# Expert weights through the adjacency's ring of raw tiles, in four loads, with a new order of the work

### What is the reference?

```python
def _L0_gnn_ref(user_feat, item_feat, adj, W_item, b_item, W_user, b_user):
    h = item_feat @ W_item.T + b_item
    b = user_feat @ W_user.T + b_user
    return relu(adj @ h + b)

def _L0_ffn_ref(x, Wg, bg, bias, W1, b1, W2, b2):          # 8 experts of 256, top 2
    topk_vals, topk_idx = top_k(x @ Wg + bg + bias, 2)
    combine = (one_hot(topk_idx, 8) * softmax(topk_vals)[..., None]).sum(axis=1)
    h = relu(einsum('td,edh->teh', x, W1) + b1)
    y = einsum('teh,ehd->ted', h, W2) + b2
    return einsum('ted,te->td', y, combine)

x = x + _L0_gnn_ref(layernorm(x), item_feat, adj, W_item, b_item, W_user, b_user)
x = x + _L0_ffn_ref(layernorm(x), Wg, bg, bias, W1, b1, W2, b2)
```

### What does the change do?

The two weight tensors are stacked into one, so that one load of 512 KB brings a quarter of W1 and the same quarter of W2. The four loads take places in the adjacency's ring of six, ahead of chunks 14, 17, 20 and 23 (chunks 0 to 19 are block 0). ScalarE copies and GpSimd subtracts a whole load in one instruction. All four folds go to the bank `y`; the first one now waits until all of h is made. The waits that tied the weights to the buffers of x go. All tables of slots are new.

```diff
-W_PIECES = 8
+W_PIECES = 4
+
+W_BEFORE = [14, 17, 20, 23]
+PLACE_OF_CHUNK = [c + sum(first <= c for first in W_BEFORE) for c in range(CH)]
+PLACE_OF_W = [first + i for i, first in enumerate(W_BEFORE)]
+PLACES = CH + W_PIECES
...
-LOAD_ITEM = [-22, -9, -9, -8, -8, -8, -8, -7, -4, 10, 10, 10, 10, 20, 29, 36, 42, 42, 42, 48]
+LOAD_ITEM = [-24, -24, -3, 5, 5, 5, 5, 5, 5, 9, 18, 28, 28, 28, 50, 50, 50, 55, 55, 55]
...
-H_MADE = [-23, -23, -23, -23, -23, -21, -6, -5, 10, 13, 24, 25, 26, 28, 31, 32, 45, 54, 54, 60]
+H_MADE = [-20, -20, -19, -19, -19, -19, -10, 12, 13, 16, 18, 18, 20, 20, 22, 41, 41, 41, 44, 48]
...
-W_LOAD = [11, 30, 41, 78, 79, 115, 115, 132]
-W_SPLIT = [17, 28, 31, 77, 90, 114, 114, 129]
-W_LOW = [68, 68, 75, 79, 82, 91, 94, 114]
-FOLD = [31, 94, 111, 132]
-B2_FIRST = 81
-B2_LAST = 127
+W_SPLIT = [35, 46, 60, 62]
+W_LOW = [-23, -19, -13, -11]
+FOLD = [51, 52, 71, 78]
+B2_LAST = 87
...
-        w_raw = [x1T[:, 1, :], xT_sb[:, :]] * (W_PIECES // 2)
+        w_raw = [raw[:, p % RING, :].rearrange("p (k n) -> p k n", k=2) for p in PLACE_OF_W]
...
+        def wait_for_place(engine, p):
+
+            if p >= RING and p - RING in PLACE_OF_W:
+                engine.wait_ge(w_lo_made, PLACE_OF_W.index(p - RING) + 1)
+                engine.wait_ge(w_folded, PLACE_OF_W.index(p - RING) + 1)
+            elif p >= RING:
+                engine.wait_ge(*adj_low_of(PLACE_OF_CHUNK.index(p - RING)))
...
             def load_w(i):
-                if i == 0:
-
-                    sp.wait_ge(select_made, 1)
-                if i == 3:
-
-                    sp.wait_ge(x1_ready, 1)
-                if i >= 2:
-
-                    sp.wait_ge(w_lo_made, i - 1)
-                if i >= 2 and i % 2 == 1:
-                    sp.wait_ge(w_folded, i // 2)
-                sp.dma_start(w_raw[i], (w1, w2)[i % 2][i // 2]).then_inc(w_loaded[i], 16)
+                wait_for_place(sp, PLACE_OF_W[i])
+                sp.dma_start(raw[:, PLACE_OF_W[i] % RING, :], w[i]).then_inc(raw_loaded[PLACE_OF_W[i] % RING], 16)
...
             def fold(j):
 
-                i = 2 * j + 1
-                pe.wait_ge(w_loaded[i], 16)
+                pe.wait_ge(*loaded(PLACE_OF_W[j]))
                 if j == 0:
                     pe.wait_ge(fold_ready, 1)
-                if j == 1:
 
                     pe.wait_ge(h_lo_made, GROUPS)
...
                     if s == TURN_LN[b]:
-                        if b == 0:
-
-                            pe.wait_ge(b2_steps, 1)
-                        else:
+                        if b > 0:
...
                 if b > 0:
 
                     act.wait_ge(x1_ready, b)
-                if b < 2:
-
-                    act.wait_ge(w_lo_made, (2, W_PIECES)[b])
-                    act.wait_ge(w_folded, (1, W_PIECES // 2)[b])
...
             def w_hi_part(i):
-                act.wait_ge(w_loaded[i], 16)
-                copy((w1_hi, w2_hi)[i % 2][:, quarter(i // 2)], w_raw[i]).then_inc(w_hi_made, 1)
+                act.wait_ge(*loaded(PLACE_OF_W[i]))
+                copy(w_hi[:, :, quarter(i)], w_raw[i]).then_inc(w_hi_made, 1)
...
-                pool.tensor_tensor((w1_lo, w2_lo)[i % 2][:, quarter(i // 2)], w_raw[i],
-                                   (w1_hi, w2_hi)[i % 2][:, quarter(i // 2)], ALU.subtract).then_inc(w_lo_made, 1)
+                pool.tensor_tensor(w_lo[:, :, quarter(i)], w_raw[i], w_hi[:, :, quarter(i)],
+                                   ALU.subtract).then_inc(w_lo_made, 1)
...
                 if b == 1:
 
-                    dve.wait_ge(w_lo_made, W_PIECES)
+                    dve.wait_ge(select_made, 1)
...
-            def b2_first():
-
-                dve.wait_ge(b2_loaded, 16)
-                dve.wait_ge(w_folded, 1)
-                dve.tensor_tensor(b2_raw, turn_b[0:CR, 0:D], b2_raw, ALU.add).then_inc(b2_steps, 1)
```

More of the change, by code:

```diff
@@ L75 @@
 X_AFTER = (0, 1)
-LOAD_ITEM = [-22, -9, -9, -8, -8, -8, -8, -7, -4, 10, 10, 10, 10, 20, 29, 36, 42, 42, 42, 48]
-LOAD_ADJ = [-24, -23, 4, 8, 8, 8, 8, 14, 14, 14, 27, 27, 27, 27, 39, 56, 56, 56, 56, 56, 56, 56, 56, 56, 56,
[4 rows of a table removed]
-LOAD_X_FIRST = 6
-LOAD_SMALLS = -22
-H_MADE = [-23, -23, -23, -23, -23, -21, -6, -5, 10, 13, 24, 25, 26, 28, 31, 32, 45, 54, 54, 60]
-H_FULL = [-24, -21, -21, -6, -4, -3, -2, 9, 14, 19, 20, 21, 21, 31, 44, 45, 49, 52, 57, 61]
-H_HIGH = [-23, -21, -19, -19, -15, -9, -8, 6, 6, 6, 16, 17, 22, 25, 35, 38, 45, 57, 57, 57]
@@ L87 @@
-H_LOW = [-8, -8, -5, -4, -1, 2, 12, 17, 19, 29, 29, 29, 31, 31, 49, 50, 50, 63, 64, 68]
-HI_AT = [-23, -14, -10, -9, -9, -7, -7, -5, 13, 19, 20, 27, 30, 33, 33, 46, 46, 46, 54, 57, 58, 58, 58, 63,
[4 rows of a table removed]
-LO_AT = [-2, -2, -2, -2, -2, -1, 7, 20, 29, 30, 43, 43, 45, 45, 45, 51, 51, 59, 62, 64, 65, 69, 73, 93, 93,
[4 rows of a table removed]
+LOAD_ITEM = [-24, -24, -3, 5, 5, 5, 5, 5, 5, 9, 18, 28, 28, 28, 50, 50, 50, 55, 55, 55]
+LOAD_ADJ = [-22, -21, -21, -3, 15, 16, 16, 24, 38, 52, 52, 52, 52, 52, 53, 78, 96, 96, 96, 96, 96, 96, 96, 96,
[4 rows of a table added]
@@ new lines @@
+LOAD_X_FIRST = -24
+LOAD_SMALLS = 17
+H_MADE = [-20, -20, -19, -19, -19, -19, -10, 12, 13, 16, 18, 18, 20, 20, 22, 41, 41, 41, 44, 48]
+H_FULL = [-24, -24, -24, -22, -15, -2, -2, 4, 7, 12, 17, 18, 18, 23, 33, 39, 42, 48, 55, 55]
+H_HIGH = [-24, -23, -23, -14, -14, 3, 3, 3, 11, 15, 15, 15, 23, 23, 33, 34, 35, 37, 44, 44]
+H_LOW = [-24, -23, -22, -15, -10, 6, 6, 8, 13, 13, 19, 19, 24, 28, 38, 53, 55, 56, 63, 63]
+HI_AT = [-24, -24, -21, -16, -14, -14, -10, 10, 16, 22, 28, 30, 30, 34, 37, 37, 51, 51, 51, 51, 61, 61, 62,
[4 rows of a table added]
@@ L98 @@
+LO_AT = [-24, -24, -24, -17, -2, 3, 7, 23, 26, 26, 34, 35, 38, 54, 63, 64, 69, 69, 69, 73, 74, 75, 75, 85, 85,
[4 rows of a table added]
 ADJ_AT = list(range(ADJ_SLOTS))
 ONE, TWO, TAIL_SLOT = TILES, 2 * TILES, 3 * TILES
[L101 to L133, removed]
@@ L134 @@
-W_LOAD = [11, 30, 41, 78, 79, 115, 115, 132]
-W_SPLIT = [17, 28, 31, 77, 90, 114, 114, 129]
-W_LOW = [68, 68, 75, 79, 82, 91, 94, 114]
-FOLD = [31, 94, 111, 132]
-B2_FIRST = 81
-B2_LAST = 127
+SMALLS = -1
+SMALLS_LOW = 46
+X_STATS_FIRST = -24
+LOAD_X = [None, 89, 177]
+TURN_XR = [12, 90, 186]
+X_BIAS = [-2, 95, 188]
+X_STATS = [None, 108, 184]
+X_ROOT = [None, 59, 182]
+X_SHIFT = [-19, 117, 189]
+X_NORM = [16, 131, 197]
+TURN_X = [31, 136, 208]
+XLN_LO = [71, 130, 230]
+USER = [78, 145, 224]
+X1 = [78, 157, 241]
@@ new lines @@
+TURN_X1 = [79, 161, 254]
+X1_SHIFT = [84, 167, 261]
+X1_NORM = [77, 160, 363]
+TURN_LN = [86, 170, 271]
+LN_LO = [102, 173, 279]
+GATE = [89, 174, 280]
+ROUTE_TOP = [95, 178, 307]
+ROUTE_EXP = [98, 183, 302]
+TURN_C = [97, 184, 341]
+SPREAD = [98, 189, 355]
+RESULT = [208, 429, 429]
+STORE = [287, 380, 380]
+X1_ROOT = [10, 168, 273]
+X1_MEAN = [83, 164, 258]
+LN_HI = [90, 175, 268]
+ROUTE_SHARE = [101, 180, 310]
+WGT_COPY = [102, 197, 342]
+COMB = [100, 186, 341]
+XLN_HI = [24, 144, 239]
+W_SPLIT = [35, 46, 60, 62]
@@ L141 @@
+W_LOW = [-23, -19, -13, -11]
+FOLD = [51, 52, 71, 78]
+B2_LAST = 87
 LAYER1 = [
[3 rows of a table removed]
[3 rows of a table added]
 ]
 WEIGH = [
[3 rows of a table removed]
[3 rows of a table added]
 ]
 SPLIT_HI = [
[3 rows of a table removed]
[3 rows of a table added]
 ]
 SPLIT_LO = [
[3 rows of a table removed]
[3 rows of a table added]
 ]
 LAYER2 = [
[3 rows of a table removed]
-]
-HIGH_BY_VECTOR = [(1, 2, 3, 8, 10, 11, 12), (4, 14, 15), (10,)]
-LOW_BY_VECTOR = [(), (0, 1, 3), (3, 5, 7, 10)]
[3 rows of a table added]
+]
+HIGH_BY_VECTOR = [(9, 11, 12), (2,), (5, 6, 7, 9)]
+LOW_BY_VECTOR = [(7, 11), (13,), (8, 12, 15)]
 SLOTS = TAIL_SLOT + 193
@@ L173, with build @@
 S_WI, S_BI, S_START = 0, 128, 256
-def build(nc, adjT, itemT, x, w1, w2, consts, selector, start, b2_rows, outT):
+def build(nc, adjT, itemT, x, w, consts, selector, start, b2_rows, outT):
     with ExitStack() as ctx:
@@ L190, in build @@
         h_lo = sb("h_lo", [P, TILES - 1, D], F32R)
[L191 to L194, removed]
+        w_hi = sb("w_hi", [P, 2, HC * P], F32R)
+        w_lo = sb("w_lo", [P, 2, HC * P], F32R)
+        w1_hi, w2_hi = w_hi[:, 0, :], w_hi[:, 1, :]
+        w1_lo, w2_lo = w_lo[:, 0, :], w_lo[:, 1, :]
         cst = sb("cst", [P, C_END])
@@ L275, in build @@
         item_loaded = [sem(f"item_loaded{i}") for i in range(ITEMS)]
-        w_loaded = [sem(f"w_loaded{i}") for i in range(W_PIECES)]
         select_made = sem("select_made")
@@ L388, in adj_low_of, with loaded @@
             return (lo_by_pool, by_pool) if c in ADJ_LOW_BY_POOL else (lo_ready, c + 1 - by_pool)
+        def wait_for_place(engine, p):
[4 more added lines that the diff above has]
+                engine.wait_ge(*adj_low_of(PLACE_OF_CHUNK.index(p - RING)))
+        def loaded(p):
+            return raw_loaded[p % RING], 16 * (p // RING + 1)
         def high_of(b, k):
@@ L413, in load_adj @@
                 w = WIDTHS[b]
[L414 to L418, removed]
+                p = PLACE_OF_CHUNK[c]
+                wait_for_place(sp, p)
```

(68 more changed lines are left out.)

### What does the profiler show before the change?

How to read it: one execution, slowest core, us unless ns; L and a number is a source line. 1 busy time by engine, 2 the same in 40 slices (tenths; PEclk the granted TensorE clock), 3 DMA queues, 4 the chain that set the end, 5 groups by cost and what they waited for, 6 DMA issues and landing times.

```text
span 258.6 us, 3817 instructions; the slowest of 8 cores (252.3 to 258.6 us)
## 1 busy us (share of the span) xinstructions
PE 232.7 (90%) x1268; PEld 199.2 (77%) x1268; DVE 212.2 (82%) x381; ACT 148.9 (58%) x204; POOL 79.2 (31%) x60
## 2 busy tenths in 40 slices
PE   0488895899988999998999989999999999999995
PEld 0477794699966788885888868888888888877883
DVE  1169959589979898979969999998899877988981
ACT  1049246476748476385697476875985632426440
POOL 0000201210012030244370257600072007947883
PEclk9999999599997999999999999999999999999999
DMA  6996998998789998998997999689899900000101
GB/s 143 290 310 197 304 303 290 281 319 279 221 275 272 307 375 244 283 347 227 355 323 201 303 320 322 210 288 325 307 266 311 341 8 1 1 4 0 40 0 40
DMA packets 19873, 59.74 MB, mean 231 GB/s; under 512 B 2263, under 2 KB 3604, under 8 KB 19854
## 3 DMA queue, kind: packets, MB, share of 16 engines
q1 hardware_dynamic: 19854, 59.50, 73.0%
HBM read 58.85 MB, written 0.64 MB: 230 GB/s over the span
## 4 chain that ended last, share of the span: by engine, by line
PE 62%; DVE 15%; DMA 12%; issue 4%; ACT 2%; POOL 1%; SPq 1%; DVEq 0%; ACTq 0%
PE acc L474 14%; PE acc L476 14%; PE acc L475 14%; DMA raw<-adjT_dram 9%; DVE adj_lo L832 6%; PE hid L488 3%; DMA items<-itemT_dram 3%; PE hid L474 3%; PE hid L476 3%; PE hid L475 2%; DVE hid L847 2%; DVE h_lo L858 2%; PE y L474 2%; PE y L476 1%; PE y L475 1%
## 5 line engine op out<-in xcount | busy, mean ns | idle before, releaser
L656 ACT ACTIVATE adj_hi<-raw 128x1000 fp32r<-128x1000 f32 (+1 forms) x115 | 109.4, 972 | 44.9 <-DMA raw<-adjT_dram 29.2
L832 DVE TENSOR_TENSOR adj_lo<-raw,adj_hi 128x1000 fp32r<-128x1000 f32 x98 | 117.9, 1231 | 15.3 <-ACT adj_hi L656 8.1
L474 PE MATMUL acc<-adj_hi,h_hi 128*128 128x500 f32 (+1 forms) x234 | 86.1, 368 | 2.4 <-ACT h_hi L656 1.2
L476 PE MATMUL acc<-adj_hi,h_lo 128*128 128x500 f32 (+1 forms) x234 | 83.0, 355 | 0.0
L475 PE MATMUL acc<-adj_lo,h_hi 128*128 128x500 f32 (+1 forms) x234 | 83.0, 355 | 0.0
L776 POOL TENSOR_TENSOR hid_lo<-hid_sb,hid_hi 128x250 fp32r<-128x250 f32 (+1 forms) x29 | 38.6, 1343 | 73.0 <-ACT hid_hi L656 41.2
L474 PEld LDWEIGHTS acc<-adj_hi,h_hi 128*128 128x128 f32 x234 | 44.7, 191 | 9.7 <-issue 2.5
L476 PEld LDWEIGHTS acc<-adj_hi,h_lo 128*128 128x128 f32 x234 | 44.6, 191 | 6.0
L475 PEld LDWEIGHTS acc<-adj_lo,h_hi 128*128 128x128 f32 x234 | 44.8, 191 | 4.6
L488 PE MATMUL hid<-x1T,items 128*128 128x128 f32 x120 | 19.2, 319 | 16.6 <-DMA items<-itemT_dram 10.2
L488 PEld LDWEIGHTS hid<-x1T,items 128*128 128x128 f32 x120 | 17.4, 227 | 17.8 <-issue 10.1
(11 more groups left out here) (127 smaller groups left out, 277.1 us busy)
## 6 DMA issues: line engine op xcount, KB each, us to landing
raw<-adjT_dram SPq DMA_DIRECT2D x97, 500.0 KB, 6.5
items<-itemT_dram SPq DMA_DIRECT2D x19, 256.0 KB, 7.8
x1T<-w_dram SPq DMA_DIRECT2D x4, 256.0 KB, 6.2
xT_sb<-w_dram SPq DMA_DIRECT2D x4, 256.0 KB, 4.6
raw<-adjT_dram SPq DMA_DIRECT2D x2, 250.0 KB, 5.3
x_rows<-x_dram SPq DMA_DIRECT2D x2, 224.0 KB
raw<-adjT_dram SPq DMA_DIRECT2D x1, 375.0 KB, 5.0
outT_dram<-x1T SPq DMA_DIRECT2D x3, 125.0 KB, 1.8
```

What stands on the lines that cost most here:

```text
L474: pe.matmul(out, hi, m_hi, start=start, stop=False)
L476: return pe.matmul(out, lo, m_hi, start=False, stop=stop)
L656: return act.activation(out, in_, ACT.Copy)
L832: last = dve.tensor_tensor(adj_lo[:, c % LO_RING, 0:n], raw[:, c % RING, 0:n], adj_hi[:, c % HI_RING, 0:n], ALU.subtract)
```

### What were the times without the change?

| | before |
|---|---|
| median of 3 runs | 262.91 us |
| the profiled execution: time / span of its slowest core | 260.43 us / 258.6 us |
| TensorE busy (matmul) | 232.7 us, 90% of the span |
| VectorE busy | 212.2 us, 82% |
| ScalarE busy | 148.9 us, 58% |
| GpSimd busy | 79.2 us, 31% |
| moved by DMA | 59.74 MB, mean 231 GB/s |
| granted TensorE clock, by core | 0.978 to 1.000 |

### Did it help?

The kernel now needs 0.63% more time.

The changed kernel takes 263.72 us (median of 20 runs, 262.05 to 275.26) against 262.16 us for the kernel before in as many runs: a ratio of 1.0063, 95% interval [1.0036, 1.0091]. It is slower by 1.6 us, little but clear of the noise. The ratios leave out executions in which the cores of a die showed a lower granted clock, such as the one of 275.26 us. Measured a second time, 262.74 us against 260.60, the ratio was 1.0103 [1.0071, 1.0134]. The profiled execution of the changed kernel is close to its median (263.57 us), the one of the kernel before was among its fastest (260.43 us), so the two traces stand about 3 us apart, more than the medians do. What follows uses differences between stretches, and means of all eight cores where a single core could mislead.

The account below looks back on a forecast made before the run. TensorE and the loads together were taken to bound the kernel. The sum was 262.9 - 1 (waits) - 0.5 (splits) - 2 (block 0) + 1.5 (ring) = 260.9 us, with a range of 255.5 to 267.5 us.

Parts of the forecast that it names:

- h is finished earlier, and TensorE can run with fewer holes: 2 us: In block 0, h done 12 slots earlier on TensorE and x's bias not waiting for weights win 2 of 10.6 us idle.
- What the ring loses is 1.5 us: Ring places with weights held for GpSimd and fold, four times, and two folds ahead of earlier-landing chunks, cost 1.5 us.
- the strongest way to slower: Folds at slots 52 and 78 stop TensorE for landing loads, some 3 us each; the time ends near 268 us.
- Two waits of a weight load, 4.0 and 2.3 us, go, worth 1 us: Two weight-load waits that held back later loads go; most of their 6.3 us is hidden, 1 us counted as won.
- Larger splits of the weights save 0.5 us: Larger weight splits save instruction starts on ScalarE and GpSimd, engines that have room; 0.5 us counted as won.
- The tail keeps its work: Behind 225 us the work stays the same; nothing counted for it in the sum.

### Why the prediction missed

The prediction said 260.9 us, a little faster; the kernel became 1.6 us slower (ratio 1.0063 [1.0036, 1.0091]). The measured 263.72 us lay inside the range of 255.5 to 267.5 us, but above the time of the kernel before and not below it. Figures of stretches below are means of the eight cores of one traced execution each; "work" is an estimate, TensorE's matmul records at their full-speed pitch in the traces.

**The main cause.** Each fold of a weight load with b1 stands in TensorE's in-order list and reads the raw weights, and these now lie in the adjacency's ring. So a fold that waits stops TensorE, and keeps a place of the ring from the next adjacency load. The first fold had also been made to wait for all of h. SyncE waited 8.8 us for folds (0 before). Between 60 and 70 us the loads fell from 259 to 179 GB/s, and TensorE stood still, once 2.5 us in a piece on the slowest core, and then ran at half its clock (mean granted clock 0.72, 1.00 before). In a run with as many fold matmuls at nearly the same places, but fed from h, so that they wait for no load and hold no place, the kernel took 261.27 us where the changed one took 262.74 and the old one 260.60: the ratio went from 1.0103 to 1.0036, about two thirds of the loss. (With only the first fold freed from its wait for h, SyncE's waits for folds fell to 2.5 us, but the ratio was 1.0072 [1.0039, 1.0104] on another chip: no gain in time is shown for that alone.) With the weight loads behind block 0's and the folds between the steps of its layer norm, SyncE waited 36 us for folds and the kernel took 281.4 us, though that run moved more than the folds.

How the folds cost this time shows in the clock. With them fed from h, TensorE's idle time between 12 and 100 us was the same (11.2 us against 11.1), and the loads between 60 and 70 us came at 215 GB/s instead of 200, still below the 259 of the kernel before. The time lost at the lower clock fell from 4.7 to 2.8 us by 100 us, and TensorE had done 1.8 us more work by then. What part the late loads had in this was not separated.

**"h is finished earlier, and TensorE can run with fewer holes: 2 us."** The first half was right: the last low part of h was made at 61.2 us instead of 70.0, and by 50 us TensorE had done 29.7 us of work instead of 26.8. The second half is a step that failed. The holes moved; they did not become fewer. TensorE's idle time fell from 8.0 to 4.7 us between 12 and 50 us and grew from 2.8 to 6.7 us between 50 and 100 us, so that it was 11.4 us in all instead of 10.9. The lower clock took 4.9 us between 50 and 100 us instead of 1.5, a term that the sum did not have. (It is the shortfall of the granted clock times the length of the stretch.) Idle and clock give 7.3 of the 7.5 us of work that these 50 us lost (37.2 against 44.7). By 100 us TensorE was 4.6 us behind (66.9 against 71.5), and in a second trace of the same kernel 3.2. Even with the folds fed from h it was 1.4 us behind, with 11.2 us of holes. The gain of 2 us did not reach the end even then.

**"What the ring loses is 1.5 us."** Here the mechanism was incomplete. The step counted how long a place is held for GpSimd and a fold in itself. It did not follow what the fold waits for: its list position in TensorE, and the new wait for the last low part of h, which comes from items that are loaded late (slots 50 and 55). The sentence on the strongest way to slower did name two other folds, at 3 us each, and a time near 268 us, but it stood outside the sum. In the traces those waits for the weights' landing came to 1.2 us together; the first fold, which the sentence did not name, stopped TensorE for 3.3 us. Freeing all folds was worth 1.5 us, as much as the whole term. The holds for GpSimd's low parts, 2.8 us of SyncE's waits in the changed kernel and 5.0 in the one with its folds fed from h, were not priced by a run, so the size of the whole term is not known.

**"Two waits of a weight load, 4.0 and 2.3 us, go, worth 1 us."** They went, but 8.8 us of waits for folds and 2.8 for the weights' low parts came in their place, so no gain is to be seen. The Trainium skill says on the page "DMA: Bandwidth & Descriptors", section "Anatomy of one DMA — SWDGE (gpsimd) path", that DMA engines do not wait on semaphores, and any such wait happens on the issuing sequencer before dispatch; the traces agree: SyncE stood up to 6.7 us at one load's wait, and no later load was issued meanwhile.

**"Larger splits of the weights save 0.5 us."** GpSimd's busy time fell from 79.2 to 72.1 us, but GpSimd has room. No run tested this alone.

**"The tail keeps its work."** It does not: from block 2's sum being added to x to the last result it is 40.4 us instead of 39.3. TensorE runs one more product of block 1 there (3 matmuls, 0.68 us), which is moved work. The rest is not. The gaps between TensorE's matmul starts in the tail, beyond their full-speed pitch, are 1.1 us instead of 0.6, in both traces of the changed kernel and in the one with its folds fed from h alike. The sum put this at nothing. No run changed the tail alone.

**What stays open.** With the folds out of the way 1.0036 is left, under 1 us. Two things are to be seen in the traces, and neither was tested. One is the tail: in the trace of that kernel block 2's sum came 0.9 us earlier than in the kernel before, and its mean span was 0.5 us longer all the same. The other is the loads between 40 and 50 us, ahead of every fold of these kernels: 189 to 199 GB/s in the changed kernel and in the one with its folds fed from h, 296 before; by 60 us 16.0 to 16.4 MB had been moved instead of 16.7. The place of the weights ahead of block 0's end was not settled either: with them behind block 0 and the folds fed from h, the sum of block 0 came 4 us earlier and the kernel was slower (1.0138), but in that run places were held up to 5.1 us for GpSimd's low part. That a ring place given to weights costs where the engine that frees it has something else to wait for is the reading of these waits, and not a test of its own.

### What carries over to other kernels?

A buffer in a shared ring is held by its slowest reader, and an in-order engine's reader is as slow as everything ahead of it in that engine's list: before moving a tensor into a ring, follow every reader of a place to what it and its predecessors wait for. Where one engine is nearly full for the rest of the kernel (here TensorE from 100 us on), compare how much work it has done by a given moment; block ends and single waits mislead, as block 0 ended 4 to 8 us earlier in kernels that were slower. Work that is done earlier is no gain until the holes are counted over the whole stretch: here 3 us more were done by 50 us, and the holes of 12 to 100 us were as large as before. A mechanism that can be named with its rows belongs in the sum, not only in the sentence on the other side.

### What did the runs show of the hardware?

A short stand of TensorE could cost more than itself. In the changed kernel's slowest core, after 2.54 us of idle, a fold's 8 matmul records took 1.89 us instead of 1.06, and 250-column matmuls came every 0.21 us instead of 0.12 until 67.8 us, some 6 us after the restart: the two levels of 1.2 and 2.4 GHz. The Trainium skill describes this on the page "TensorE: Matmul & The Clock Gate", section "What's actually happening": the throttled state is the default, and activity releases it; the trace agrees, with 0.66 granted between 60 and 70 us. Not every stand did so: core 7 of the kernel before stood for 2.0 us at 45 and at 75 us and kept the full clock until 252 us.

The sum of the idle time alone does not say what the clock takes. With the folds fed from h TensorE stood as long between 50 and 100 us (6.4 us against 6.6 in the changed kernel measured beside it), and the time lost at the lower level fell from 3.8 to 1.7 us, enough for the 1.5 us that the run won. Its longest single waits were a little shorter (2.8 us against 3.3, mean of the cores), but whether their length or their place made the difference was not tested.
